# One-hots of the sources kept from the first layer of a graph network: stored there, loaded in the other two

## The chip, the cores and the metric

One Trainium2 chip, of which the kernel uses one core. The metric is the device time of one execution in microseconds (us); less is better.

## What is computed

A graph with 6250 nodes and 206250 edges (each edge in both directions, and a loop at each node), sorted by destination. Two blocks follow each other, each on a normalized copy of x and added to x. The first has three layers; the second is attention over the edges, which the change touches only in the branch for unusual inputs.

```python
for i in range(L):                                   # L = 3
    msg = jax.nn.relu(x[src] + edge_attr)            # 206250 x 128
    aggr = jax.ops.segment_sum(msg, dst, num_segments=N_NODES)
    h = x + aggr
    h = h @ W1[i] + b1[i]
    h = jax.nn.relu(_bn(h, g_mlp[i], be_mlp[i]))
    h = h @ W2[i] + b2[i]
    h = _bn(h, g_out[i], be_out[i])
    if i != L - 1:
        h = jax.nn.relu(h)
    x = h
```

The edges, `src` and `dst` are the same in all three layers; only x differs.

## The kernel before

Edges come in groups of 1024. Two thirds of the groups are taken in **supergroups** of four (4096 edges), M = 34 of them, numbered m; the other third is taken in pairs of single groups ("old" edges), one pair beside each supergroup from m = 1 on.

In the first layer (l = 0) VectorE works out a slot for every edge of a supergroup, so that the edges of one slot tile all have their source in one block of 128 nodes. GpSimd scatters the edge rows, with source and destination in two more columns, to these slots in a DRAM tensor `slots_d`: 32 indirect transfers a supergroup (`scatter`, L731). The slots have first been filled with blanks (`fill`). ScalarE writes the two columns (`pairs`, L956), four times a supergroup, before the eight scatters of each of its four groups. A supergroup has 51 tiles (`TILES`) of 128 slots. The second and third layers read the same slots back (`read_back`, L643) and scatter nothing.

The tiles are taken in 13 **quads** of four tiles, the last of three. For a quad q, in every layer:

- `spread` (TensorE, L1036): brings the sources of a tile, converted to bf16 by `convert` (ScalarE, L950), to all partitions, in `tps`.
- `select` (ScalarE, L939 and L942): makes of it a one-hot, relu(1 - |source - partition|), in `esel`, which has two buffers.
- `gather` (TensorE, L1052): one-hot times the block's rows of x. x is kept in three bf16 parts in `zp`, so there are three matmuls a tile.
- `sum_quad` (VectorE): L830 makes the one-hot of the destinations, L834 adds the edge rows to the gathered ones.
- `relu_quad` (ScalarE, L933).
- `sums` (TensorE, L1063): message times destination one-hot, added up over the supergroup in `wps`.

TensorE's order in a quad is `sums` of quad q - 2, `gather` of q, `spread` of q + 2; ScalarE's is `relu_quad` of q, `select` of q + 2. Written behind certain quads stands other work: `add_supergroup` (L843) behind 3; `messages` of the old edges (VectorE, L851, L859, L862) behind 4 and 8; ScalarE's relu of them (L961) at 5 and 9; their sums `window` (TensorE, L1078) behind 8 and 10; `add_window` (L868) behind 9 and 11. The rows of x for old edges come by 16 indirect transfers of GpSimd a supergroup (`gathers`, L741), started by L862.

SyncE issues the large transfers in program order. In the second and third layers, per supergroup:

```python
if not (isinstance(m, int) and m + 1 >= M):
    sp.wait_ge(s_qa, m * QUADS + QB)       # the supergroup before is added up
    read_back(m + 1, 1 - par)
if not (isinstance(m, int) and m >= OLD):
    old_edges(m)                           # waits for window 0, then for window 1
```

At the start of the second layer it also loads the inputs x into `xres` (L710), which lies in the tile `xden`; in the first layer `xden` holds `eaS`, `blank` and the slot arithmetic. After each layer's sums comes a dense block: two matmuls and two batch norms.

## Time and profile before

| | us |
|---|---|
| median of 3 runs | 7374.66 |
| lowest and highest run | 7374.4, 7378.26 |
| the profiled execution | 7369.91 |
| its span, first to last instruction | 7368.2 |
| TensorE matmul busy, share of the span | 5535.3, 75% |
| TensorE weight load busy | 5008.5, 68% |
| VectorE busy | 4115.6, 56% |
| ScalarE busy | 2985.8, 41% |
| GpSimd busy | 4409.2, 60% |
| mean granted TensorE clock | 0.790 of full speed |

Busy times of a whole span mix stages that have different limits, so they are a table of contents at most: what bounds a stage is read from that stage. A matmul row is pipelined, and fp32 matmuls count as two rows each; weight-load rows don't overlap each other. "Idle before" is the time for which the engine had nothing, and the arrow names what ended it.

### The profile page before, as it was taken

The page shows a single profiled execution, that of the slowest core. Times are in us where ns is not written, and L with a number is a line of the kernel's source. Part 1 is how long each engine was busy: PE and PEld are TensorE (multiplying, and loading weights), DVE is VectorE, ACT ScalarE, POOL GpSimd, SP SyncE. Part 2 cuts the span into 40 slices and gives each one's busy share as a digit, 9 for nine tenths or more (in the row PEclk, how much of TensorE's full clock was granted, in tenths as well). Part 3 has the DMA queues.
Part 4 walks back from the last instruction along what each step waited for, and adds up shares of the span by engine and source line. Part 5 has one row for each costly group of instructions (what it writes and reads, how often), then busy time and mean ns, then how long its engine had stood idle before and what let it go on. Part 6 is the DMA issues. An engine that isn't in the chain of part 4 may idle for free. (4 is left out here: it accounts for less than half of the span.)

```text
span 7368.2 us, 131677 instructions
## 1 busy us (share of the span) xinstructions
PE 5535.3 (75%) x46539; PEld 5008.5 (68%) x46540; DVE 4115.6 (56%) x8551; ACT 2985.8 (41%) x5016; POOL 4409.2 (60%) x4309
## 2 busy tenths in 40 slices
PE   2556555556656889898798989787888888878886
PEld 1555555555555888888688888676777777767773
DVE  5555555555554666666666666614444444444444
ACT  2444444444444877777777777600000000000000
POOL 3777777777773444444244444227777777777740
PEclk8777777777777999999899999856777777777765
DMA  7555555565553544444344444213333333333221
GB/s 171 201 200 191 205 205 204 208 209 193 200 193 115 193 157 172 160 169 157 124 172 159 170 166 163 86 49 80 79 82 83 79 78 79 82 81 81 78 50 35
DMA packets 579329, 1023.64 MB, mean 139 GB/s; under 512 B 205428, under 2 KB 402546, under 8 KB 565830
## 3 DMA queue, kind: packets, MB, share of 16 engines
q1 hardware_dynamic: 415250, 722.87, 28.5%
q0 software_dynamic: 137216, 285.72, 13.5%
q10 hardware_dynamic: 26676, 12.92, 0.6%
q8 instruction: 73, 1.20, 0.1%
q14 instruction: 114, 0.93, 0.0%
HBM read 806.56 MB, written 214.59 MB: 139 GB/s over the span
## 5 line engine op out<-in xcount | busy, mean ns | idle before, releaser
L741 POOL DMA_INDIRECT work<-table,idx x1584 | 1533.8, 968 | 1432.5 <-DVE idx L862 840.3
L1519 POOL DMA_INDIRECT work<-table,idx x1616 | 1679.5, 1039 | 758.1 <-issue 513.8
L1063 PE MATMUL wps<-work 128*128 128x136 f32 x10404 | 1685.9, 310 | 146.0 <-ACT work L933 142.0
L830 DVE TENSOR_TENSOR work<-nps,ring 128x544 f32<-128x544 f32 (+1 forms) x1326 | 943.9, 712 | 1414.0 <-PE wps L1063 1372.5
L1063 PEld LDWEIGHTS wps<-work 128*128 128x128 f32 x10404 | 1461.2, 210 | 194.1 <-ACT work L933 190.9
L731 POOL DMA_INDIRECT slots_d<-xden x1088 | 1178.1, 1083 | 364.2 <-issue 315.8
L933 ACT ACTIVATE work<-work 128x512 f32<-128x512 f32 (+1 forms) x1326 | 813.6, 614 | 1055.2 <-DVE work L834 1042.0
L1052 PE MATMUL nps<-zall,work 128*128 128x128 bf16 (+1 forms) x15606 | 1186.7, 230 | 35.6 <-ACT work L942 3.3
L1052 PEld LDWEIGHTS nps<-zall,work 128*128 128x128 bf16 x15606 | 1027.8, 104 | 128.6 <-ACT work L942 89.6
L942 ACT ACTIVATE work<-work,onec 128x512 bf16<-128x512 bf16 (+1 forms) x1326 | 946.5, 714 | 43.2
L834 DVE TENSOR_TENSOR work<-nps,ring 128x512 f32<-128x512 f32 (+1 forms) x1326 | 898.9, 678 | 102.6 <-PE nps L1052 98.4
L1036 PE MATMUL tps<-identb,work 128*128 128x128 bf16 x5202 | 538.1, 229 | 504.6 <-ACT work L950 493.1
L939 ACT ACTIVATE work<-tps,minus 128x512 bf16<-128x512 f32 (+1 forms) x1326 | 876.6, 661 | 8.2 <-PE tps L1036 8.2
L1740 ACT COPY work<-tps 128x512 f32<-128x512 f32 x202 | 118.4, 586 | 1736.6 <-PE tps L1534 1736.6
L1603 DVE TENSOR_TENSOR ring<-nps,work 128x1024 f32<-128x1024 f32 x202 | 247.4, 1225 | 991.1 <-DMA work<-table,idx 991.0
L1541 PE MATMUL nps<-we,work 128*128 128x256 f32 x1616 | 675.2, 512 | 136.6 <-ACT work L1740 136.6
L1575 PE MATMUL wps<-work 128*128 128x64 f32 x3232 | 591.9, 360 | 187.2 <-issue 128.4
L1078 PE MATMUL nps<-work 128*128 128x64 f32 x3168 | 453.3, 304 | 363.3 <-ACT work L961 224.1
L1036 PEld LDWEIGHTS tps<-identb,work 128*128 128x128 bf16 x5202 | 369.9, 103 | 513.0 <-ACT work L950 464.0
L1575 PEld LDWEIGHTS wps<-work 128*128 128x128 f32 x3232 | 563.6, 270 | 195.4 <-issue 194.7
L1078 PEld LDWEIGHTS nps<-work 128*128 128x128 f32 x3168 | 428.0, 217 | 382.4 <-DVE acc L868 232.1
L1541 PEld LDWEIGHTS nps<-we,work 128*128 128x128 f32 x1616 | 303.3, 234 | 202.2 <-ACT work L1740 202.2
(263 smaller groups left out, 5203.7 us busy)
## 6 DMA issues: line engine op xcount, KB each, us to landing
ring<-slots_d SPq DMA_DIRECT2D x102, 3315.0 KB, 11.0
work<-in_edge_attr SPq DMA_DIRECT2D x195, 512.0 KB
xden<-in_edge_attr SPq DMA_DIRECT2D x136, 512.0 KB, 4.9
slots_d<-xden SPq DMA_DIRECT2D x68, 994.5 KB
work<-in_edge_attr SPq DMA_DIRECT2D x201, 256.0 KB
work<-table,idx POOLq DMA_INDIRECT x3200
slots_d<-xden SPq DMA_DIRECT2D x68, 663.0 KB
slots_d<-xden POOLq DMA_INDIRECT x1088
```

The source lines that it names most:

```text
L731: nc.gpsimd.indirect_dma_start(slots_d, bass.IndirectOffsetOnAxis(ap=sloti[:, par, j * J + c:j * J + c + 1], axis=0), eaS[:, j % 2, c * CW ...
L741: nc.gpsimd.indirect_dma_start(gx[:, s, j * D:(j + 1) * D], None, table, bass.IndirectOffsetOnAxis(ap=idx[:, s, j:j + 1], axis=0),).then_i ...
L830: nc.vector.tensor_tensor(edst[:, i, 0:n, :], iotap.unsqueeze(1).to_broadcast([P, n, SW]), slotted[:, par, q * QT:q * QT + n, D:D + 1].to_ ...
L834: nc.vector.tensor_tensor(emsg[:, i, 0:n * D].rearrange("p (t d) -> p t d", d=D), nps[:, i, 0:n * D].rearrange("p (t d) -> p t d", d=D), s ...
L942: nc.scalar.activation(esel[:, i, 0:n], esel[:, i, 0:n], ACT.Relu, bias=onec[:, 0:1], scale=-1.0).then_inc(s_sel, 1)
L1036: last = nc.tensor.matmul(tps[i][:, t * P:(t + 1) * P], slb[:, par, q * QT + t:q * QT + t + 1].to_broadcast([P, P]), identb[:, :], start=T ...
L1052: last = nc.tensor.matmul(nps[:, i, t * D:(t + 1) * D], esel[:, i, t * P:(t + 1) * P], zp[:, bass.ds(s, 1), k, :].rearrange("p a d -> p (a ...
L1063: last = nc.tensor.matmul(wps[par][:, 0:SW], emsg[:, i, t * D:(t + 1) * D], edst[:, i, t, :], start=(q == 0 and t == 0), stop=(q == QUADS ...
L1078: last = nc.tensor.matmul(nps[:, 2, 0:WIN], ea[:, s, j * D:(j + 1) * D], hot[:, s, j, :], start=(j == 0), stop=(j == J - 1))
L1519: nc.gpsimd.indirect_dma_start(gx[:, s, j * DH:(j + 1) * DH], None, table2, bass.IndirectOffsetOnAxis(ap=idx[:, s, j:j + 1], axis=0)).then ...
L1541: nc.tensor.matmul(nps[:, 2 * s + t // 2, (t % 2) * 2 * D:(t % 2 + 1) * 2 * D], eft[:, s, t * P:(t + 1) * P], we2[:, :, :].rearrange("p a ...
L1575: nc.tensor.matmul(wps[s][:, 0:WIN], msg[:, s, j * D:(j + 1) * D], hot[:, s, j, :], start=(j == 0), stop=(j == J - 1))
```

## The change

In the first layer every one-hot quad that `select` makes is also stored to a new DRAM tensor `onehot_d`, from ScalarE's queue. `select` of a quad now waits until the store from the same `esel` buffer, two quads ago, has landed. In the other two layers there is no `convert`, `spread` or `select`: SyncE loads the one-hots of a whole supergroup in three pieces (quads 0 to 4, 5 to 8, 9 to 12) into `kept`, which takes `xden`'s place, and `gather` reads them there. A piece of the next supergroup is loaded when `gather` is through with the same piece of this one. In these layers `window` 1 stands behind quad 11 in place of 10, and `add_window` 1 behind 12 in place of 11. As `xden` is in use, the inputs x are loaded in the dense block of the last layer. Some semaphores of branches that don't run on these inputs are shared, to make room for the new ones.

```diff
+    onehot_d = nc.dram_tensor("onehot_d", (M * P, TILES * P), BF16).ap()
+        kept, x_e = cut(xden, 0, (TILES, P), BF16)
+        PIECES = (0, 5, 9, QUADS)
...
+                    def one_hots(n, part):
+                        t0, t1 = PIECES[part] * QT, min(TILES, PIECES[part + 1] * QT)
+                        if not (isinstance(n, int) and n == 0):
+                            sp.wait_ge(s_ga, n * QUADS + (QB - QUADS + PIECES[part + 1]))
+                        sp.dma_start(kept[:, t0:t1, :],
+                                     onehot_d[bass.ds(n * P, P), t0 * P:t1 * P].rearrange("p (t e) -> p t e", e=P)
+                                     ).then_inc(s_back[part], 16)
...
                     def other_layer(m, mh, par):
-                        if isinstance(m, int) and m == 0:
-                            return
-                        if not (isinstance(m, int) and m + 1 >= M):
+                        more = not (isinstance(m, int) and m + 1 >= M)
+                        if more and not (isinstance(m, int) and m == 0):
                             sp.wait_ge(s_qa, m * QUADS + QB)
                             read_back(m + 1, 1 - par)
-                        if not (isinstance(m, int) and m >= OLD):
+                        if more:
+                            one_hots(m + 1, 0)
+                            one_hots(m + 1, 1)
+                        if not (isinstance(m, int) and (m == 0 or m >= OLD)):
                             old_edges(m)
+                        if more:
+                            one_hots(m + 1, 2)
...
-                            if q == 11:
+                            if q == (11 if l == 0 else 12):
                                 add_window(m - 1, 1)
...
-                    def select(m, par, q):
+                    def select(m, mh, par, q):
                         i, n = (par + q) % 2, tiles_of(q) * P
                         a.wait_ge(s_sp, m * QUADS + QB + q + 1)
+                        if not (isinstance(m, int) and m == 0 and q < 2):
+                            a.wait_ge(s_keep1[i], mh * (16 * QUADS) + (par * QUADS + q) // 2 * 16)
...
+                        a.wait_ge(s_sel, m * QUADS + QB + q + 1)
+                        a.dma_start(onehot_d[bass.ds(m * P, P), q * QT * P:q * QT * P + n], esel[:, i, 0:n]
+                                    ).then_inc(s_keep1[i], 16)
...
-                            if after is not None:
-                                select(*after)
+                            if l == 0 and after is not None:
+                                m_, par_, q_ = after
+                                select(m_, mh if par_ == par else mh + par, par_, q_)
...
-                        pe.wait_ge(s_sel, m * QUADS + QB + q + 1)
+                        if l == 0:
+                            pe.wait_ge(s_sel, m * QUADS + q + 1)
+                        elif q in PIECES:
+                            pe.wait_ge(s_back[PIECES.index(q)], m * 16 + ((l - 1) * M * 16 + 16))
...
-                            if after is not None:
+                            if l == 0 and after is not None:
                                 spread(*after)
...
-                            if not begin and q == 10:
+                            if not begin and q == (10 if l == 0 else 11):
                                 window(m - 1, 1)
```

TensorE, second layer, inside the loop over supergroups, from the spread behind quad 8 on; before:

```order
L1036 MATMUL tps<-identb,work 128x128 x4
L1069 REGISTER_ALU
L1074 ISA
L1078 MATMUL nps<-work 128x64 x8
L1063 MATMUL wps<-work 128x136 x4
L1046 REGISTER_ALU
L1052 MATMUL nps<-zall,work 128x128 x12
L1036 MATMUL tps<-identb,work 128x128 x4
...
L1036 MATMUL tps<-identb,work 128x128 x3
L1072 REGISTER_ALU
L1078 MATMUL nps<-work 128x64 x8
```

The same place of the changed kernel (L1108 is L1078's line there, L1093 is L1063's, L1082 is L1052's):

```order
L1108 MATMUL nps<-work 128x64 x8
L1089 REGISTER_ALU
L1093 MATMUL wps<-work 128x136 x4
L1082 MATMUL nps<-zall,xden 128x128 x12
L1089 REGISTER_ALU
L1093 MATMUL wps<-work 128x136 x4
L1082 MATMUL nps<-zall,xden 128x128 x12
L1089 REGISTER_ALU
L1093 MATMUL wps<-work 128x136 x4
L1082 MATMUL nps<-zall,xden 128x128 x12
L1102 REGISTER_ALU
L1108 MATMUL nps<-work 128x64 x8
```

Three pairs of `sums` and `gather` now stand between the two windows where two stood, and no spread.

ScalarE, first layer, inside the loop, one quad and the start of the next with the waits of each; before:

```order
L933 ACTIVATE work<-work 128x512 [waits s_qa]
L938 REGISTER_ALU
L939 ACTIVATE work<-tps,minus 128x512 [waits s_sp]
L942 ACTIVATE work<-work,onec 128x512 [waits s_abs]
L954 ISA
L955 ISA [waits s_slot]
L956 COPY xden<-xden 128x8x2 [waits s_el0]
```

And in the changed kernel (L951, L960, L963 and L980 are L933, L939, L942 and L956 there):

```order
L951 ACTIVATE work<-work 128x512 [waits s_qa]
L957 REGISTER_ALU
L959 REGISTER_ALU [waits s_sp]
L960 ACTIVATE work<-tps,minus 128x512 [waits s_keep10]
L963 ACTIVATE work<-work,onec 128x512 [waits s_abs]
L966 ISA [waits s_sel]
L966 DMA onehot_d<-work 128x512
L978 ISA
L979 ISA [waits s_slot]
L980 COPY xden<-xden 128x8x2 [waits s_el0]
```

Behind each select there is a wait for its end and a transfer, and ahead of it a wait for an older transfer.

SyncE, second layer, inside the loop, one supergroup of the changed kernel (L650 is the read-back, L665 a piece of one-hots, L293 the old edges; before, the L664 and L665 rows were not there):

```order
L650 ISA [waits s_qa]
L650 DMA ring<-slots_d 128x6630
L664 ISA
L665 ISA [waits s_ga]
L665 DMA xden<-onehot_d 128x2560
L664 REGISTER_ALU
L665 ISA [waits s_ga]
L665 DMA xden<-onehot_d 128x2048
L657 REGISTER_ALU
L293 ISA [waits s_win0]
L293 DMA work<-in_edge_attr 128x1024
```

The wait for `gather` of quad 8 now stands ahead of the wait for window 0, and the third piece behind the edges of window 1.

## Rows read from the trace of the kernel before

**Rows 1.** Third layer: PE, PEld, DVE, ACT, POOL busy; PEclk, DMA share, GB/s
```profile
3700.00:4600.00 900.00, 808.44 (x9156) 774.42 (x9157) 594.45 (x1002) 699.05 (x1140) 424.49 (x435) 0.96 0.46 165
```
**Rows 2.** Timeline: second windows' weight loads, third layer (start, us, engine, line)
```profile
3712.51 1.81 PEld L1078 LDWEIGHTS nps<-work 128*128 128x128 f32 x13 [2.03 <-issue]
...
4045.57 1.53 PEld L1078 LDWEIGHTS nps<-work 128*128 128x128 f32 x13 [2.03 <-issue]
...
4077.57 1.65 PEld L1078 LDWEIGHTS nps<-work 128*128 128x128 f32 x13 [2.03 <-issue]
...
4575.42 1.75 PEld L1078 LDWEIGHTS nps<-work 128*128 128x128 f32 x15 [2.03 <-issue]
```
**Rows 3.** Groups by line, 3700 to 4600 us: busy, mean ns, idle before
```profile
L741 POOL DMA_INDIRECT work<-table,idx x435 | 424.5, 976 | 475.8 <-DVE idx L862 354.2 <-issue 121.6
...
L1063 PEld LDWEIGHTS wps<-work 128*128 128x128 f32 x2769 | 362.7, 198 | 44.2 <-ACT work L933 44.1
...
L1052 PEld LDWEIGHTS nps<-zall,work 128*128 128x128 bf16 x4143 | 258.8, 100 | 27.4 <-ACT work L942 18.5
...
L1078 PEld LDWEIGHTS nps<-work 128*128 128x128 f32 x864 | 104.4, 197 | 54.9 <-issue 54.9
```
**Rows 4.** Timeline, TensorE's weight loads: a steady quad, and sums after messages
```profile
4025.48 0.70 PEld L1052 LDWEIGHTS nps<-zall,work 128*128 128x128 bf16 x12
...
4026.14 0.27 PEld L1036 LDWEIGHTS tps<-identb,work 128*128 128x128 bf16 x4
...
4026.36 1.00 PEld L1063 LDWEIGHTS wps<-work 128*128 128x128 f32 x8
...
4027.33 0.73 PEld L1052 LDWEIGHTS nps<-zall,work 128*128 128x128 bf16 x12
...
4033.03 0.99 PEld L1063 LDWEIGHTS wps<-work 128*128 128x128 f32 x8 [1.00 <-ACT work L933]
```
**Rows 5.** Timeline: the last quads of the third layer, without spread
```profile
4709.44 1.00 PEld L1063 LDWEIGHTS wps<-work 128*128 128x128 f32 x8
...
4711.09 1.00 PEld L1063 LDWEIGHTS wps<-work 128*128 128x128 f32 x8
```
**Rows 6.** Busy time by stretches of one microsecond; PEclk is third from the end
```profile
4001.00:4002.00 1.00, 0.83 (x15) 0.66 (x12) 0.74 (x2) 1.00 (x2) 0.70 (x1) 1.00 0.23 66
...
4015.00:4016.00 1.00, 1.00 (x9) 0.93 (x8) 0.28 (x1) 0.00 (x0) 0.95 (x1) 0.50 0.60 201
```
**Rows 7.** Groups by line, 1200 to 1900 us, first layer
```profile
L731 POOL DMA_INDIRECT slots_d<-xden x352 | 382.3, 1086 | 107.3 <-issue 102.7 <-ACT xden L956 4.6
...
L741 POOL DMA_INDIRECT work<-table,idx x168 | 160.3, 954 | 51.2 <-issue 51.2
...
L933 ACT ACTIVATE work<-work 128x512 f32<-128x512 f32 (+1 forms) x143 | 88.7, 620 | 201.0 <-DVE work L834 198.9 <-issue 0.7
```
**Rows 8.** Timeline of one supergroup in the first layer
```profile
1394.19 0.29 ACT L950 CAST work<-ring 128x51 bf16<-128x51 f32 x1 [8.78 <-DMA ring<-slots_d]
...
1402.65 0.72 ACT L942 ACTIVATE work<-work,onec 128x512 bf16<-128x512 bf16 x1
...
1405.92 0.67 ACT L939 ACTIVATE work<-tps,minus 128x512 bf16<-128x512 f32 x1
...
1430.61 0.19 ACT L956 COPY xden<-xden 128x16 f32<-128x16 f32 x1
...
1433.58 1.21 POOL L731 DMA_INDIRECT slots_d<-xden  x1 [0.30 <-issue]
```
**Rows 9.** Transfers: time to landing of edge loads; one line's issues (ns min/median/max)
```profile
xden<-in_edge_attr SPq DMA_DIRECT2D x136, 512.0 KB, 4.9
...
L972 ACTq DMA_DIRECT2D table<-ring x39: 254/367/1173, 112.5 to 3595.4; - x39
```
**Rows 10.** SyncE's issues of x (timeline), and a dense block by stretches
```profile
2381.66 23.43 SPq L710 DMA_DIRECT2D xden<-in_x  x13
...
2335.00:2380.00 45.00, 28.01 (x55) 11.71 (x56) 31.10 (x60) 18.92 (x30) 0.20 (x1) 0.80 0.02 6
```

More of the change, by code:

```diff
@@ L546, in gnn_program @@
         s_sel = sem("s_sel")
+        s_keep1 = [sem(f"s_keep1{i}") for i in range(2)]
+        s_back = [sem(f"s_back{i}") for i in range(3)]
         s_abs = sem("s_abs")
@@ L703, in _ @@
                         read_back(0, 0)
+                        for part in range(3):
+                            one_hots(0, part)
                         old_edges(0)
                         weights()
[L706 to L710 removed]
                         sp.wait_ge(s_tab, (l + 1) * ROWS * 16)
@@ L990, in iteration @@
                                 pairs(m + 2, par, 1)
-                            if not end and q == (10 if l == 0 else 8):
+                            if l == 0 and not end and q == 10:
                                 convert(m + 1, mh + par, 1 - par)
@@ L1017, in _ @@
                         pairs(1, 1, 1)
-                    convert(0, 0, 0)
-                    select(0, 0, 0)
-                    select(0, 0, 1)
+                    if l == 0:
+                        convert(0, 0, 0)
+                        select(0, 0, 0, 0)
+                        select(0, 0, 0, 1)
                     by_supergroup(a, iteration)
@@ L1144, in _ @@
                     flag = flag_on(sp)
+                    if l == L - 1:
+                        sp.wait_ge(s_io, 14)
+                        for c in range(CH):
+                            for t, k, n, rows_ in node_rows(x, c):
+                                sp.dma_start(xres[0:n, t:t + k, :], rows_).then_inc(s_x, 16)
+                        sp.wait_ge(s_x, 2 * ROWS * 16)
+                    sp.nop(nofuse=True)
                     with sp.If(flag > 0):
@@ L1782, in _ @@
                     with sp.Fori(0, G) as g:
-                        sp.wait_ge(m_row, (g + 1) * (16 * J))
+                        for h in range(2):
+                            sp.wait_ge(g_row[h], (g + L * G + 1) * (8 * J))
                         sp.dma_start(by_group(mx_d, g), lg[:, :, :].rearrange("p j h -> p (j h)")
@@ L1795, in _ @@
                     with p.Fori(0, G) as g:
-                        p.wait_ge(m_idx, g + 1)
+                        p.wait_ge(g_idx, g + (L * G + 1))
                         p.nop(nofuse=True)
@@ L1884, in _ @@
                 a.nop(nofuse=True)
-        h_load, h_msg, h_hot, h_win, h_acc, h_zero = (
-            sem(f"h_{x}") for x in ("load", "msg", "hot", "win", "acc", "zero"))
+        h_hot, h_win, h_acc, h_zero = (sem(f"h_{x}") for x in ("hot", "win", "acc", "zero"))
         with nc.Block() as block:
```

60 lines of the change are left out of this document (29 added, 31 removed).

## The prediction

> **What bounds the kernel now.** I read the busy table by stretches first, to find the stages; then the groups by line of one stage at a time; then the timeline of one supergroup in each stage; and the one-microsecond clock rows last. The first layer runs from about 175 to 2335 us, the other two from about 2409 to 3510 and 3620 to 4715 us, the rest is the attention part and is not touched.
>
> In the third layer [rows 1] TensorE has its weight loads busy 774 of 900 us, VectorE 594, ScalarE 699, GpSimd 424. A supergroup's second window stands at 3712.51 and 26 supergroups later at 4575.42 [rows 2], so one supergroup takes 862.9 / 26 = 33.19 us. The weight-load row is the one that I add up, because its operations don't overlap each other: 774.4 busy + 44.2 + 27.4 + 54.9 idle [rows 3] = 900.9, so those three groups hold all of TensorE's idle time. Per supergroup (900 / 33.19 = 27.1 of them) that is 1.63 us in front of the sums, waiting for ScalarE's relu, 1.0 in front of the gather, most of it for the select (18.5 / 27.1 = 0.68), and 2.03 in front of the second window. TensorE is the bound, with these three waits.
>
> One steady quad [rows 4]: gather from 4025.48, spread from 4026.14, sums from 4026.36, next gather at 4027.33. So gather 0.66, spread 0.22, sums 0.97 to 1.00, together 1.85 to 1.88. A quad without spread exists in this trace, at the very end of the third layer: sums begin at 4709.44 and the next at 4711.09 [rows 5], 1.65 apart, at full clock.
>
> The clock: of the 26 distances between second windows 7 are 32.0 us (4045.57 to 4077.57 is one, [rows 2]) and the other 19 are 33.6, by which the sum 7 x 32.0 + 19 x 33.6 = 862.4 comes out. In each of the 19, the granted clock falls to 0.50, the level of 1.2 GHz in place of 2.4, shortly after the 2.03 us of idleness ahead of the second window, and comes back [rows 6]. A dip costs 33.6 - 32.0 = 1.6 us.
>
> The first layer is another case. Over 1200 to 1900 us GpSimd's two groups are busy 382.3 + 160.3, and idle 107.3 + 51.2, all but 4.6 of it the issue of the next one [rows 7]: 701 of 700 us. GpSimd never stops there; TensorE, VectorE and ScalarE follow it.
>
> **The change, layers two and three.** What goes: spread (51 one-column-wide broadcasts against the identity), both halves of select and the convert. On TensorE spread is 0.22 us a quad, 12.75 quads' worth of tiles: **-2.80** per supergroup. The gather's wait for select goes: **-0.68**.
>
> Window. It is moved behind one more quad. Take G, the start of gather 8. The trace gives the chain for its twin at quad 4: gather at 4027.33, and the sums that need the message-laden VectorE's next quad at 4033.03 [rows 4], G + 5.70. The relu of the edges (1.04 us) follows, so its messages are there at about G + 6.75. TensorE without spread reaches the moved window after gather 8, window 0 (104.4 / 27.1 / 2, at most 1.93, about 1.8 at full clock), sums 7, gather 9, sums 8, gather 10, sums 9, gather 11: 4 x 0.66 + 3 x 1.00 + 1.8 = G + 7.4. It doesn't wait: **-2.03**. At its old place it would have come at G + 5.8 and waited 1.0, so the move is worth 1 us of that. VectorE's addition of the window is behind quad 12, where nothing waits for it.
>
> What grows is the wait that spread has covered. At quad 4 the same chain ends at G + 5.70 and doesn't shorten, as it is VectorE's and ScalarE's. TensorE then has gather 4, sums 3, gather 5, sums 4, gather 6 = 3 x 0.66 + 2 x 1.00 = 3.98, where it had 3 x 0.22 more. So the wait of 1.00 in [rows 4] becomes about 1.70. At quad 8 window 0 covers it (3.98 + 1.8 = 5.78). Two small ones I estimate at 0.3 each: VectorE's and ScalarE's loop over two quads comes to about 3.4 us, against 2 x 1.65, and the supergroup's addition is in front of quad 4. Together 2.3 where 1.63 was: **+0.67**.
>
> Sum: 33.19 - 2.80 - 0.68 - 2.03 + 0.67 = **28.35 us**. I leave the clock in it as it is, 19 dips in 26: the 1.70 us in one piece at quad 5 replaces the 2.03 at the window, and is nearly as long. That is 4.84 saved, 33 times in each of two layers, 319 us. The first supergroup of a layer has no windows and saves 2.8; ahead of it the first select pair (0.67 + 0.72, [rows 8]) and two spreads (0.44) are gone, 1.8. Twice 4.6 is 9. Total 328.
>
> Transfers there. One supergroup's one-hots are 128 x 6528 x 2 bytes = 1.67 MB. Now 165 GB/s use a share of 0.46 [rows 1], so full engines move 359 GB/s; 5.5 MB a supergroup become 7.1 MB, 20 us of 28.4. Each piece is asked for when TensorE has finished with the piece before in the same place, and needed 8 or 9 quads (13 us) later. The read-back ahead of the first piece (3.4 MB, 9.5 us at that rate) is issued some five quads earlier; 512 KB have been seen to land in 4.9 us [rows 9]. I take nothing. If that cover went, a piece would be late by its own 1.8 us or so, three times a supergroup: at most 66 x 5.4 = 356, which would eat the gain. GpSimd needs 16 gathers x (0.976 + 0.28) = 20 us of 28.4, and waits 354.2 / 27.1 = 13 us now [rows 3]; 8 remain. VectorE's 594 / 27.1 = 21.9 fits too.
>
> **The change, first layer.** Thirteen stores of 128 KB per supergroup go on ScalarE's queue. Each waits for its own select to finish and is issued in 0.37 us [rows 9]; and select of quad q waits for the store of quad q - 2. Queued behind both on ScalarE are the next relu, on which TensorE's sums wait, and the two pair copies (L956), on which GpSimd's scatters wait. What counts is the path to the last pair copy, after quad 8's select. It ends now at 1430.80, and the first scatter that needs it, the 25th of the supergroup's 32, starts at 1433.58 [rows 8]: 2.8 us of slack. Read-back landed at 1394.19, so eleven quads lie in 36.4 us. Were nothing absorbed, 11 x 0.43 = 4.7 us would leave GpSimd 1.9 late, 34 times, +65 us. But ScalarE idles 201.0 us in front of relu in 11 supergroups [rows 7], 18 each, waiting for VectorE with its long slot operations; only some three quads in this path are back to back on ScalarE. I take about 1 us of delay, within the slack: **0**. A gain is excluded, because GpSimd's 48 transfers are untouched.
>
> The store's landing is not in the trace. From below it may be as good as hidden; from above, 4.9 us for four times the bytes [rows 9]. The tightest gap between a select's end and the select after next is 1403.37 to 1405.92, 2.55 us [rows 8]. With 4.9 the warm quads would each be late, some 3 to 4 us by the last pair copy, 1 to 2 beyond the slack: +34 to +68 us. I take some 2.3, nearer to a small transfer. The Trainium skill (DMA: Bandwidth & Descriptors, Anatomy of one DMA) gives about 2.0 us fixed plus bytes over 436 GB/s, which by that page would be 2.3 us for 128 KB and leave the sum as it is; no row here shows it.
>
> **The residual x** is loaded in the last layer's dense block instead of at layer two's start. SyncE's issuing took 23.4 us [rows 10]; such a block takes some 40 us, with the transfer engines at a share of 0.02. Nothing. If that cover were too short, it would cost what hangs over, under 10 us.
>
> The profiled execution took 7369.9 us (span 7368.2), 4.8 under the median of the runs. 7369.9 - 328 = 7042 on its scale; on that of the runs about **7045**.
>
> **Rivals.**
> B. The clock stays up: no idle piece reaches 2 us any more. For it: waits of 1.0 us at quad 5 are not followed by a dip now. Against: 1.70 is close to 2.03. It gives 66 x 19/26 x 1.6 = 77 less, 6968.
> C. The first layer is late by 1 to 2 us a supergroup, through the store's landing or the issue: 7079 to 7113. For it, a slack of only 2.8.
> D. More dips: one each supergroup is 66 x 7/26 x 1.6 = 28 more, 7073; a second one each time 106 more, 7179. For it, TensorE gets shorter work around waits that stay. The Trainium skill (TensorE: Matmul & The Clock Gate, A second HAM failure mode) says that micro-idles between groups of matmuls can make the clock oscillate. Against: with weight loads busy 0.66 of a microsecond behind the relu wait, the clock stayed full [rows 6].
> E. Slower than before, by one mechanism: ScalarE sits waiting for each store. For eleven quads in 5.5 pairs to take 36.4 + 2.8 + 328/34 = 48.9 us, a pair must take 8.9, so with 1.4 of select and 0.4 of issue a store must land in 7.1 us or more. From there on the kernel is slower; at 8 us it would be 5.5 x 0.9 x 34 = 168 over, 7540. Against: four times the bytes land in 4.9.
>
> **Chances.** A, the forecast, 7045 (its own range 7025 to 7068): 0.58. B 0.15, C 0.13, D 0.09, E 0.03, no difference 0.02 (late pieces that eat the gain just so). The range reaches to B and takes in C and the mild part of D: 6955 to 7130. No change is within 0.2% (15 us), about what the measurement can tell. Faster 0.95, same 0.02, slower 0.03.
>
> **What would show it.** In layers two and three: a supergroup of 28.4 us (27.1 to 28.4 by the dips); quads of 1.65 to 1.70; no idle time in front of the window; one wait of about 1.7 for relu at quad 5; no waits of TensorE for a transfer. In the first layer: GpSimd idle for issue only, some 63.5 us a supergroup as now. It is wrong if GpSimd waits for L956, if gathers wait for the one-hots, or if the wait at quad 5 is another size.

## The result

| | us | ratio to the kernel before, 95% interval |
|---|---|---|
| before, median of 4 runs | 7374.53 | |
| changed, median of 4 runs (6981.72 to 6988.86) | 6984.98 | 0.9474, 0.9457 to 0.949 |
| forecast (range 6955 to 7130) | 7045 | |

The profiled execution took 6986.11 us (span 6984.3), against 7369.91: 383.8 less. The forecast was 328 less. The time lies in the range, and 60 us under the forecast, near rival B (6968).

### The profile page after: what moved, and what is told of

The parts are those of the page before. It is cut to its first block and busy times, and to the rows that moved or that the text cites. A ratio compares the mean times of both kernels' runs of the same rounds, so it can differ in the third digit from the quotient of the medians.

```text
span 6984.3 us, 125037 instructions
## 1 busy us (share of the span) xinstructions
PE 5249.7 (75%) x43071; PEld 4733.0 (68%) x43072; DVE 4077.3 (58%) x8551; ACT 1922.8 (28%) x3180; POOL 4412.3 (63%) x4309
## 5 line engine op out<-in xcount | busy, mean ns | idle before, releaser
L1093 PE MATMUL wps<-work 128*128 128x136 f32 x10404 | 1624.7, 302 | 206.6 <-ACT work L951 192.7
L1093 PEld LDWEIGHTS wps<-work 128*128 128x128 f32 x10404 | 1394.4, 202 | 278.4 <-ACT work L951 228.5
L951 ACT ACTIVATE work<-work 128x512 f32<-128x512 f32 (+1 forms) x1326 | 822.0, 620 | 1627.3 <-DVE work L852 1550.1
L1082 PE MATMUL nps<-zall,xden 128*128 128x128 bf16 (+1 forms) x10404 | 727.3, 219 | 11.5 <-DVE zall L893 11.5
L1615 PEld LDWEIGHTS wps<-work 128*128 128x128 f32 x3232 | 568.9, 273 | 183.4 <-issue 182.8
L1082 PEld LDWEIGHTS nps<-zall,xden 128*128 128x128 bf16 x10404 | 657.2, 98 | 27.9 <-DVE zall L893 12.1
L1108 PE MATMUL nps<-work 128*128 128x64 f32 x3168 | 443.8, 300 | 244.1 <-ACT work L985 238.6
L1108 PEld LDWEIGHTS nps<-work 128*128 128x128 f32 x3168 | 423.5, 215 | 250.9 <-issue 235.7
L1062 PE MATMUL tps<-identb,work 128*128 128x128 bf16 x1734 | 190.4, 238 | 499.2 <-ACT work L974 499.2
L1062 PEld LDWEIGHTS tps<-identb,work 128*128 128x128 bf16 x1734 | 131.0, 108 | 507.5 <-ACT work L974 471.0
L1082 PE MATMUL nps<-zall,work 128*128 128x128 bf16 (+1 forms) x5202 | 431.5, 242 | 37.1 <-ACT work L963 13.9
L1584 PEld LDWEIGHTS tps<-wea,work 128*128 128x128 f32 x1616 | 385.8, 239 | 76.1
## 6 DMA issues: line engine op xcount, KB each, us to landing
slots_d<-xden SPq DMA_DIRECT2D x68, 994.5 KB
```

The lines of the kernel that those rows point to most:

```text
L951: nc.scalar.activation(emsg[:, i, 0:n], emsg[:, i, 0:n], ACT.Relu).then_inc(s_qr, 1)
L1082: last = nc.tensor.matmul(nps[:, i, t * D:(t + 1) * D], sources, zp[:, bass.ds(s, 1), k, :].rearrange("p a d -> p (a d)"), start=(k == 0), ...
L1093: last = nc.tensor.matmul(wps[par][:, 0:SW], emsg[:, i, t * D:(t + 1) * D], edst[:, i, t, :], start=(q == 0 and t == 0), stop=(q == QUADS ...
L1108: last = nc.tensor.matmul(nps[:, 2, 0:WIN], ea[:, s, j * D:(j + 1) * D], hot[:, s, j, :], start=(j == 0), stop=(j == J - 1))
L1584: last = nc.tensor.matmul(tps[s][:, 2 * t * H:2 * (t + 1) * H], eft[:, s, t * P:(t + 1) * P], wea[:, :, :].rearrange("p a h -> p (a h)"), ...
L1615: nc.tensor.matmul(wps[s][:, 0:WIN], msg[:, s, j * D:(j + 1) * D], hot[:, s, j, :], start=(j == 0), stop=(j == J - 1))
```

## The profile after

First the busy times by stretches, as in [rows 1]: the third layer, then the first.

```profile
3700.00:4300.00 600.00, 557.71 (x6340) 542.08 (x6336) 471.20 (x816) 217.92 (x332) 342.10 (x355) 1.00 0.73 263
...
1200.00:1900.00 700.00, 404.79 (x3704) 369.40 (x3704) 401.54 (x675) 301.99 (x501) 542.16 (x518) 0.78 0.66 228
```

The granted clock of the third layer is 1.00 where it was 0.96. ScalarE has gone from 699 of 900 us to 218 of 600, and the transfer share from 0.46 to 0.73. GpSimd is as busy in the first layer as before, 542 of 700.

The second windows, as in [rows 2], 22 supergroups apart:

```profile
3672.68 1.86 PEld L1108 LDWEIGHTS nps<-work 128*128 128x128 f32 x16
...
4271.36 1.75 PEld L1108 LDWEIGHTS nps<-work 128*128 128x128 f32 x15
```

(4271.36 - 3672.68) / 22 = **27.21 us** a supergroup, where [rows 2] gave 33.19. And no idle time stands behind either row: the window never waits. The groups of 3700 to 4300 us, as in [rows 3]:

```profile
L1093 PEld LDWEIGHTS wps<-work 128*128 128x128 f32 x2245 | 279.7, 190 | 52.8 <-ACT work L951 38.9 <-issue 12.7
...
L1082 PEld LDWEIGHTS nps<-zall,xden 128*128 128x128 bf16 x3371 | 212.3, 98 | 5.1
L1108 PEld LDWEIGHTS nps<-work 128*128 128x128 f32 x720 | 83.9, 192 | 0.0
```

600 / 27.21 = 22.05 supergroups. TensorE idles 52.8 / 22.05 = 2.4 us a supergroup in front of the sums, 0.2 in front of the gather, 0 in front of the windows. Of the 2.4, the profile puts 38.9 / 22.05 = 1.76 down to relu; the 12.7 us under "issue" (0.58 a supergroup) stand in front of the sums of quad 0. There is no wait for a transfer in these rows. The steady quad, the longest stop that is left, at quad 5, and a longer one of those at quad 0 (timeline, weight loads, as in [rows 4]; the last row is from an earlier supergroup):

```profile
3817.44 1.00 PEld L1093 LDWEIGHTS wps<-work 128*128 128x128 f32 x8
...
3819.10 0.99 PEld L1093 LDWEIGHTS wps<-work 128*128 128x128 f32 x8
...
3825.91 0.99 PEld L1093 LDWEIGHTS wps<-work 128*128 128x128 f32 x8 [1.67 <-ACT work L951]
```
```profile
3734.40 0.99 PEld L1093 LDWEIGHTS wps<-work 128*128 128x128 f32 x8 [0.91 <-issue]
```

A quad takes 1.66 us (3817.44 to 3819.10), the stop at quad 5 is 1.67. The one at quad 0 is 0.91 and 0.32 by turns. One microsecond of the stop at quad 5, as in [rows 6]: TensorE's rows show 0.09 busy, the clock stays at full speed.

```profile
3825.00:3826.00 1.00, 0.09 (x1) 0.09 (x1) 1.00 (x3) 0.77 (x2) 0.70 (x2) 1.00 0.93 364
3826.00:3827.00 1.00, 1.00 (x9) 0.98 (x10) 0.43 (x1) 1.00 (x2) 0.93 (x1) 1.00 0.64 244
```

The first layer. Its last addition of a supergroup (VectorE, timeline), before and then after:

```profile
2334.73 0.30 DVE L843 TENSOR_TENSOR acc<-wps,acc 128x136 f32 x1 [1.71 <-PE wps L1063]
```
```profile
2352.41 0.30 DVE L861 TENSOR_TENSOR acc<-wps,acc 128x136 f32 x1 [1.71 <-PE wps L1093]
```

It ends **17.7 us later**. The last such addition of the third layer goes from 4715.10 to 4330.40: from the one to the other lie 2380.4 us before and 1978.0 after, 402.4 less. What follows takes 2653.1 and 2653.9, so the load of x in the last dense block costs nothing. 17.7 - 402.4 + 0.8 = -383.9, which is the whole difference.

Where the 17.7 are. GpSimd's timeline has the first scatter that waits long for a pair copy, before and then after:

```profile
193.54 0.96 POOL L731 DMA_INDIRECT slots_d<-xden  x1 [14.63 <-ACT xden L956]
```
```profile
198.28 0.97 POOL L749 DMA_INDIRECT slots_d<-xden  x1 [19.71 <-ACT xden L980]
```

And the group of the scatters over the whole first layer (100 to 2400 us), before and then after:

```profile
L731 POOL DMA_INDIRECT slots_d<-xden x1088 | 1178.1, 1083 | 364.2 <-issue 315.8 <-ACT xden L956 30.4 <-DVE xden L816 17.9
```
```profile
L749 POOL DMA_INDIRECT slots_d<-xden x1088 | 1184.4, 1089 | 368.8 <-issue 323.8 <-ACT xden L980 27.0 <-DVE xden L834 17.9
```

The wait in the first supergroup is 5.1 longer, the 1088 scatters are 6.3 longer in sum (1.5 more in the gathers). The last scatter starts at 2292.17 where it started at 2280.43, and from there to the last addition it is 60.2 in place of 54.3: 5.9 more, for the last supergroup, which GpSimd doesn't pace. TensorE's clock has a part in these 5.9. The last second window of the layer, and a microsecond of the lower clock behind it, before and then after:

```profile
2325.64 1.86 PEld L1078 LDWEIGHTS nps<-work 128*128 128x128 f32 x16 [1.87 <-issue]
...
2330.00:2331.00 1.00, 1.00 (x8) 1.00 (x7) 0.47 (x1) 0.00 (x0) 0.00 (x0) 0.50 0.00 0
```
```profile
2341.72 3.49 PEld L1108 LDWEIGHTS nps<-work 128*128 128x128 f32 x16 [2.39 <-issue]
...
2346.00:2347.00 1.00, 1.00 (x6) 1.00 (x6) 0.00 (x0) 0.00 (x0) 0.00 (x0) 0.50 0.00 0
```

By the rows of one microsecond the dip lasted 3.4 us before and 6.8 after, and from the start of this window to the last addition it is 9.1 us before and 10.7 after: 1.6 of the 5.9.

In the middle no wait is added: over 1200 to 1900 us GpSimd waits for pair copies 1.8 us, against 4.6 in [rows 7]. And why the first supergroup is late stands in the timeline; the first row is a fill of blanks that SyncE issues, the second the first store's issue, on ScalarE's queue:

```profile
174.78 0.65 SPq L636 DMA_DIRECT2D slots_d<-xden  x1
...
175.42 0.41 ACTq L966 DMA_DIRECT2D onehot_d<-work  x1
...
183.41 0.69 ACT L960 ACTIVATE work<-tps,minus 128x512 bf16<-128x512 f32 x1 [5.03 <-DMA onehot_d<-work]
184.13 0.72 ACT L963 ACTIVATE work<-work,onec 128x512 bf16<-128x512 bf16 x1
184.88 0.34 ACTq L966 DMA_DIRECT2D onehot_d<-work  x1
185.27 0.63 ACT L951 ACTIVATE work<-work 128x512 f32<-128x512 f32 x1 [0.41 <-ACT work L963]
```

The third select waits 5.03 us for the first store, which took 183.41 - 175.42 = 8.0 us from its issue to landing. And a store keeps ScalarE from the next relu for 0.41 us. Selects waited for stores only 10 times in the whole layer, 12.7 us in sum.

## The experiments

Two questions. Where did 60 us beyond the forecast come from: did the clock's dips go with the stop ahead of the second window (theory 1), or with something else that the change took away, as spread or select (theory 2)? And what did the first layer's loss consist of? Two more kernels aim at the 1.67 us that are left. Each ratio is to runs of the kernel before that were taken with it; "over" and "under" the changed kernel go by its median of 6985.

### The window alone moved

```diff
 # the kernel before
-                            if q == 11:
+                            if q == (11 if l == 0 else 12):
                                 add_window(m - 1, 1)
-                            if not begin and q == 10:
+                            if not begin and q == (10 if l == 0 else 11):
                                 window(m - 1, 1)
```

> The kernel before, with nothing changed but that in layers two and three the second window stands behind quad 11 in place of 10 (and its addition behind quad 12). Spread, select and convert stay, nothing is stored or loaded. Theory 1, the clock's dips belong to the 2.03 us stop ahead of the second window: the stop is gone, the granted clock is 1.00 in both layers, a supergroup goes from 33.19 to about 33.19 - 2.03 - 19/26 x 1.6 = 30.0 us, the kernel 66 x 3.2 = 211 us under the kernel before (about 7163). Theory 2, the dips come from something else that the change took away (the spread's short matmuls, the wait for the select): they stay in some 19 of 26 supergroups, only the stop is saved, 66 x 2.03 = 134 us (about 7240).

Measured: 7176.37 us against 7367.63, ratio 0.9739 (0.9724 to 0.9754), 191 us less. The third layer by a stretch and by the group of the sums, and in the timeline two second windows, 19 supergroups apart:

```profile
3700.00:4300.00 600.00, 568.35 (x6695) 543.03 (x6695) 430.83 (x731) 511.71 (x833) 307.37 (x317) 1.00 0.51 182
...
L1063 PEld LDWEIGHTS wps<-work 128*128 128x128 f32 x2017 | 251.6, 190 | 34.0 <-ACT work L933 31.5 <-issue 2.4
```
```profile
3670.59 1.53 PEld L1078 LDWEIGHTS nps<-work 128*128 128x128 f32 x13 [0.19 <-issue]
...
4246.49 1.64 PEld L1078 LDWEIGHTS nps<-work 128*128 128x128 f32 x14 [0.16 <-issue]
```

The clock is 1.00 with spread and select as they were. A supergroup takes 30.31 us: 2.88 less than 33.19, more than the stop of 2.03 that was in it; 66 x 2.88 = 190. This speaks for theory 1, which expected 30.0 and 211. Of the missing 0.3, the stop still takes 0.19 or 0.16, and 0.12 more (2.4 us in 19.8 supergroups) is a wait in front of the sums that the kernel before did not have.

### The window earlier: a longer stop, without spread

```diff
 # the changed kernel
-                            if q == (11 if l == 0 else 12):
+                            if q == (11 if l == 0 else 10):
...
-                            if not begin and q == (10 if l == 0 else 11):
+                            if not begin and q == (10 if l == 0 else 9):
```

> The changed kernel, with the second window of layers two and three behind quad 9 in place of 11 (its addition behind quad 10). One-hots are loaded as in the changed kernel, nothing is spread. TensorE should reach that window some 2.6 us before its messages are there (gather 8, window 0, sums 7, gather 9 end 4.1 us behind the start of gather 8, the messages come 6.75 behind it). Theory 1 (dips belong to a stop of 2 us or more there): the clock falls again to 0.50 in most supergroups; time 66 x (2.6 + about 1.2) = 250 us over the changed kernel, about 7235, less what the later waits give back. Theory 2 (the dips belonged to spread or select): the clock stays at 1.00, and only the stop is paid, 66 x 2.6 = 172, about 7157 at most.

Measured: 7330.3 us, ratio 0.9947 (0.9932 to 0.9962), 345 over the changed kernel. The second window in the timeline, the first and the last row 17 supergroups apart:

```profile
3696.51 1.64 PEld L1108 LDWEIGHTS nps<-work 128*128 128x128 f32 x14 [2.74 <-issue]
...
3956.55 2.58 PEld L1108 LDWEIGHTS nps<-work 128*128 128x128 f32 x16 [2.75 <-issue]
...
4249.16 1.86 PEld L1108 LDWEIGHTS nps<-work 128*128 128x128 f32 x16 [2.75 <-issue]
```

By stretches, the microsecond in which the stop of the middle row ends, and one 2 us later:

```profile
3956.00:3957.00 1.00, 0.44 (x4) 0.45 (x5) 0.00 (x0) 0.32 (x1) 0.89 (x1) 1.00 0.69 250
3958.00:3959.00 1.00, 1.00 (x7) 1.00 (x6) 0.00 (x0) 0.00 (x0) 0.69 (x2) 0.50 0.05 12
```

The dips are back, in a kernel without spread, select or convert: the mean clock of 3700 to 4300 us is 0.92. A supergroup takes (4249.16 - 3696.51) / 17 = 32.51 us, 5.3 more than 27.21. The stop is 2.75 of it (2.6 expected); the other 2.55 lie behind it, twice what theory 1 had put. From 3690 to 4290 us the rows of one microsecond show 19 dips, one behind each stop, of 3.4 or of 6.8 us (10 and 9 of them), 5.0 in the mean; work that takes double for 5.0 us loses 2.5. So theory 1 had the sign and the place, and half the price of a dip: 250 us expected, 345 measured.

### The window back behind quad 10

```diff
 # the changed kernel
-                            if q == (11 if l == 0 else 12):
+                            if q == 11:
...
-                            if not begin and q == (10 if l == 0 else 11):
+                            if not begin and q == 10:
```

> The changed kernel with one part undone: in layers two and three the second window stands behind quad 10 again, its addition behind 11. TensorE should stop there for 2.75 - 1.65 = 1.1 us a supergroup (2.75 is the stop measured with the window behind quad 9, one quad earlier). Theory 1 (a stop of 2.0 to 2.8 us is followed by a fall of the clock, one of 1.7 or less is not): the granted clock stays at 1.00, a supergroup is 27.2 + 1.1 = 28.3 us at most, the time up to 66 x 1.1 = 73 us over the changed kernel, 7058. Theory 2 (any stop at this place, right behind window 0 and a quad, brings the clock down): 0.96 and 33 to 77 us more, 7090 to 7135.

Measured: 7057.68 us, ratio 0.9576 (0.9562 to 0.9591), 73 over the changed kernel, as theory 1 said (7058). In the timeline two second windows, 20 supergroups apart, and by stretches a microsecond in which the clock did fall:

```profile
3668.33 1.75 PEld L1108 LDWEIGHTS nps<-work 128*128 128x128 f32 x15 [1.09 <-issue]
...
4234.72 1.41 PEld L1108 LDWEIGHTS nps<-work 128*128 128x128 f32 x12 [1.09 <-issue]
```
```profile
3699.00:3700.00 1.00, 1.00 (x6) 0.92 (x6) 0.00 (x0) 0.00 (x0) 0.69 (x2) 0.50 0.32 98
```

28.32 us a supergroup, 1.11 more than 27.21, about the stop of 1.09. But the clock did not stay at 1.00, as theory 1 had it: 2 of the 20 show a dip (29.6 us in place of 28.2). So the move behind quad 11 is worth 73 us without spread. "Not followed by a dip" is a matter of how often: 2.75 us brings one each time, 2.03 in 19 of 26 before, 1.09 (with the 1.67 us at quad 5 beside it) in 2 of 20, and the 1.67 alone, in the changed kernel, in none of the 22 supergroups from 3673 to 4271 us. Over both layers, with 66 such windows, the granted clock falls 46 times in the kernel before, 2 times here (in the second layer never) and not once in the changed kernel.

### One-hots not loaded again

```diff
 # the changed kernel, layers two and three
-                        if more:
-                            one_hots(m + 1, 0)
-                            one_hots(m + 1, 1)
...
-                        if more:
-                            one_hots(m + 1, 2)
...
-        pe.wait_ge(s_back[PIECES.index(q)], m * 16 + ((l - 1) * M * 16 + 16))
+        pe.wait_ge(s_back[PIECES.index(q)], (l - 1) * 16 + 16)
```

> The changed kernel, but only the one-hots of the first supergroup are loaded in layers two and three, and used for all others (so sources are gathered wrongly): 33 x 3 loads of 0.5 to 0.67 MB a layer are gone, 1.67 MB a supergroup. Theory 1 (the transfers are hidden): within 10 us of the changed kernel, about 6985. Theory 2 (they slow the loop, by late pieces or by the indirect gathers that share the engines): 50 us or more under it, 1.5 us of each of 66 supergroups.

Measured: 6977.96 us (6976.3 to 6983.07), ratio 0.9472 (0.9458 to 0.9487), that of the changed kernel being 0.9474. The third layer:

```profile
3700.00:4300.00 600.00, 557.70 (x6344) 542.03 (x6341) 471.75 (x817) 218.85 (x333) 341.36 (x354) 1.00 0.57 202
```

TensorE's and GpSimd's rows are those of the changed kernel to 0.1 and 0.7 us, with the transfer share down from 0.73 to 0.57. The transfers are hidden, as theory 1 said.

### The stores alone

```diff
 # the changed kernel: first layer kept; layers two and three as before the change
-                            if l == 0 and after is not None:
-                                spread(*after)
+                            if after is not None:
+                                spread(*after)
...
+                        if l > 0:
+                            return
                         a.wait_ge(s_sel, m * QUADS + QB + q + 1)
                         a.dma_start(onehot_d
...
```

> The first layer of the changed kernel (each quad's one-hots are stored from ScalarE's queue, each select waits for the store of two quads before) with layers two and three of the kernel before (spread, select, convert, window behind quad 10; no one-hot is loaded). Theory 1, the first layer's loss is the stores': it ends 17 to 18 us later than in the kernel before, and the kernel takes about 17 us more, 7392; layers two and three take 1100 us each as before, with the dips. Theory 2, the loss comes from elsewhere (the loads' code, the layout in memory): the time is within 5 us of the kernel before.

Measured: 7383.09 us, ratio 1.0021 (1.0012 to 1.0031), 15.5 us over the kernel before, with an interval of 9 to 23. In the timeline, GpSimd's first long wait and the last addition of the first layer:

```profile
197.64 0.97 POOL L742 DMA_INDIRECT slots_d<-xden  x1 [18.98 <-ACT xden L975]
...
2346.63 0.30 DVE L854 TENSOR_TENSOR acc<-wps,acc 128x136 f32 x1 [1.71 <-PE wps L1084]
```

The first layer ends 11.9 us later, 4.35 of them in the first supergroup's wait (18.98 for 14.63) and 7.2 behind the last scatter (from 2285.12 to the last addition it is 61.5, before 54.3). Between the scatter above and the last one lie 2087.5 us, and 2086.9 before. In the changed kernel, with the same stores, these are 2093.9, so its 7 us more in the middle are not explained by the stores. So theory 1 holds: the loss is the stores', and it lies at the two ends.

### Smaller stores, and twice as many

```diff
 # the stores alone; first kernel: 8 KB a store
-    a.dma_start(onehot_d[bass.ds(m * P, P), q * QT * P:q * QT * P + n], esel[:, i, 0:n]
+    a.dma_start(onehot_d[bass.ds(m * P, P), q * QT * P:q * QT * P + 32], esel[:, i, 0:32]
                 ).then_inc(s_keep1[i], 16)
 # second kernel: two stores of 64 KB (waits on s_keep1 count 32 for 16)
+    for o in (0, n // 2):
+        a.dma_start(onehot_d[bass.ds(m * P, P), q * QT * P + o:q * QT * P + o + n - n // 2],
+                    esel[:, i, o:o + n - n // 2]).then_inc(s_keep1[i], 16)
```

> As store_only (13 stores a supergroup in the first layer, layers two and three as in the kernel before), but each store takes only 32 of a quad's 512 columns: 8 KB in place of 128 KB, as many issues and waits. store_only was 15.5 us (interval 9 to 23) over the kernel before, its first layer ended 11.9 us later. Theory 1 (the loss is 0.41 us of ScalarE behind each select, where no slack covers it: the first supergroup and the last): it stays, 10 us or more. Theory 2 (the loss is the bytes: stores that land late in the first supergroup, 3.56 and 2.35 us of wait in the trace of store_only, and engines shared with GpSimd's scatters): under 6 us is left.

Measured: 7377.4 us, ratio 1.0015 (1.0006 to 1.0024), 4 to 18 us over the kernel before. The last addition of the first layer is at 2340.61, 5.9 later than before and 6.0 earlier than with whole stores; GpSimd's first wait stays, 19.18. The first store and the select that waits for it, in the timeline:

```profile
176.47 0.42 ACTq L961 DMA_DIRECT2D onehot_d<-work  x1
...
183.60 0.69 ACT L953 ACTIVATE work<-tps,minus 128x512 bf16<-128x512 f32 x1 [4.16 <-DMA onehot_d<-work]
```

With 8 KB it lands after 7.1 us, with 128 KB in the kernel with the stores alone after 6.5: this wait is not one for bytes. At the other end, the last second window and a microsecond behind it, with whole stores and then with small ones:

```profile
2335.90 3.14 PEld L1099 LDWEIGHTS nps<-work 128*128 128x128 f32 x16 [2.40 <-issue]
...
2338.00:2339.00 1.00, 1.00 (x6) 1.00 (x6) 0.00 (x0) 0.00 (x0) 0.00 (x0) 0.50 0.28 92
```
```profile
2333.18 1.86 PEld L1099 LDWEIGHTS nps<-work 128*128 128x128 f32 x16 [2.40 <-issue]
...
2335.00:2336.00 1.00, 1.00 (x11) 0.98 (x11) 0.00 (x0) 0.00 (x0) 0.00 (x0) 1.00 0.15 24
```

The stop is the same, but here the clock did not fall. From the window's start to the last addition it is 10.7 us with whole stores and 7.4 with small ones, so 3.3 of the 6.0 lie in this stretch, where the clock fell in the one and not in the other. The two ratios overlap too. This kernel decides for neither theory: it rules the bytes out for the first wait, and says nothing on them for the rest of the loss.

> As store_only, but each quad's one-hots are stored by two transfers of 64 KB, so that ScalarE issues 26 in a supergroup in place of 13; the same bytes. Theory 1 (issue time): 0.34 us more a quad, the last pair copy of a supergroup 11 x 0.34 = 3.7 us later at most; in the first supergroup and in the last this is paid (+4 and +2 to 4), between them the slack of 2.8 us begins to give out: 10 to 60 us over store_only. Theory 2 (bytes): within 5 us of store_only.

Measured: 7488.18 us, ratio 1.0167 (1.0153 to 1.0181): 105 over the stores alone, more than the 10 to 60 expected. GpSimd's scatters over the first layer:

```profile
L742 POOL DMA_INDIRECT slots_d<-xden x1088 | 1174.2, 1079 | 477.1 <-issue 318.7 <-ACT xden L976 140.5 <-DVE xden L827 17.9
```

And in ScalarE's timeline the issue of two stores, and a relu behind two:

```profile
200.09 0.82 ACTq L962 DMA_DIRECT2D onehot_d<-work  x2
...
2422.78 0.63 ACT L944 ACTIVATE work<-work 128x512 f32<-128x512 f32 x1 [0.90 <-ACT work L956]
```

Waits for pair copies are 140.5 us, where they were 27.2 with the stores alone (30.4 before): that is the 105. Two issues keep ScalarE from the next relu for 0.90 us, where one took 0.41. These 0.49 us more a quad (0.34 expected) have used up the slack of 2.8 us that [rows 8] gave, and then each supergroup pays 3.2 ((2389.63 - 2285.12) / 33, the starts of the last scatters of the two kernels). The changed kernel stands close to that edge.

### The store one quad later

```diff
 # the changed kernel: order in a quad was relu_quad, select, store
+                            last = shifted(m, par, q, 1)
+                            if l == 0 and last is not None:
+                                keep(*last)          # the store of quad q + 1
                             if l == 0 and after is not None:
                                 ...                  # select of quad q + 2
```

> The changed kernel, with the store of a quad's one-hots issued one quad later, behind the next relu and ahead of the next select, so that ScalarE doesn't wait for the end of its own select before it issues. Same stores. Theory 1 (the first layer's 15 us are the 0.34 us of issue, in places where ScalarE is the bound: first supergroup and last): less than 5 us is won. Theory 2 (they are the wait for the select's end, or relus queued behind it): 10 us or more is won, the first layer ends near 2337 as before the change.

Measured: 6976.06 us (6969.21 to 6988.4), ratio 0.9468 (0.9455 to 0.948): not told apart from the changed kernel, and the first layer's last addition is at 2352.06 for 2352.41. Less than 5 us is won, as theory 1 said, but this doesn't show its cause. The edit takes away one wait and lengthens another: the store is issued one quad later, so the select that waits for it comes one quad behind it and no longer two. What the first halves of the selects (L960) waited for, over the first layer:

```profile
  DMA onehot_d<-work: 116.0, 94
```

116.0 us in 94 places, where it was 12.7 in 10. Whether the wait for the end of the select costs anything by itself stays open.

### The messages in pieces: the fastest version

```diff
 # the changed kernel, layers two and three, VectorE
-                            if q == 4:
-                                messages(m - 1, 0)
-                            if q == 8:
-                                messages(m - 1, 1)
-                            if q == 9:
+                            if l > 0 and q in (2, 6):
+                                messages(m - 1, q // 6, (0,))    # comparison
+                            if l > 0 and q in (4, 8):
+                                messages(m - 1, q // 8, (1,))    # first half of the addition
+                            if l > 0 and q in (5, 9):
+                                messages(m - 1, q // 9, (2,))    # second half, index copy
+                            if q == (9 if l == 0 else 10):
                                 add_window(m - 1, 0)
```

> The changed kernel, with VectorE's message work of layers two and three in three pieces: comparison behind quads 2 and 6, first half of the addition behind 4 and 8, second half with the index copy behind 5 and 9, the first window's addition behind quad 10. Same operations, none added. Theory 1, the 1.67 us stop ahead of sums 5 is VectorE's 2.05 us of messages in one piece: each piece of 0.6 to 0.8 us is about covered by the 0.34 us that VectorE has spare in a quad, the stop falls to under 0.7 us, the relu waits from 2.4 to about 1.0 us, a supergroup from 27.2 to about 25.8; 66 x 1.4 = 90 us under the changed kernel, about 6895. Theory 2, the loop is bound by ScalarE's edge relu or by the transfers (7.1 MB in 25.8 us would be a share of 0.77): less than 30 us.

Measured: **6914.72 us** (6912.17 to 6916.41), ratio 0.9385 (0.9371 to 0.94), 70 under the changed kernel; 90 were expected. In the timeline of the weight loads two second windows, 21 supergroups apart, what is left of the stop in the middle of a supergroup, and a stop at quad 0:

```profile
3681.05 1.86 PEld L1118 LDWEIGHTS nps<-work 128*128 128x128 f32 x16
...
3740.72 0.99 PEld L1103 LDWEIGHTS wps<-work 128*128 128x128 f32 x8 [0.92 <-issue]
...
3934.53 0.99 PEld L1103 LDWEIGHTS wps<-work 128*128 128x128 f32 x8 [0.46 <-ACT work L961]
...
4230.65 1.53 PEld L1118 LDWEIGHTS nps<-work 128*128 128x128 f32 x13
```

Where 1.67 stood there is 0.46, a supergroup takes 26.17 us, and 66 x (27.21 - 26.17) = 69. This is theory 1. The longest stop is now the one at quad 0, 0.92 or 0.32 by turns as in the changed kernel.

> As spread_messages, with VectorE's comparison for the windows behind quads 0 and 7 in place of 2 and 6. Same work. Theory 1 (what TensorE still waits for in layers two and three is VectorE's lag, 0.68 + 0.30 + 0.68 + 0.85 + 0.68 us of extra work behind quads 2 to 6 against 0.34 spare a quad): the 0.46 us stop ahead of sums 6 goes, a supergroup falls from 26.13 to about 25.6, 35 us under spread_messages, about 6880. Theory 2 (what is left is ScalarE's and the semaphores'): within 10 us of spread_messages.

The edit is `q in (0, 7)` and `q // 7` for `(2, 6)` and `q // 6`. Measured: 6922.75 us (6913.47 to 6929.09), ratio 0.9394 (0.938 to 0.9408): nothing won, and theory 1 of this run has fallen. The 0.46 us stand there again. The timeline, TensorE's weight loads and then VectorE, suggests why a wider spacing buys nothing:

```profile
3919.34 0.99 PEld L1103 LDWEIGHTS wps<-work 128*128 128x128 f32 x8 [0.46 <-ACT work L961]
...
3924.01 0.73 DVE L848 TENSOR_TENSOR work<-nps,ring 128x544 f32<-128x544 f32 x1 [1.48 <-PE wps L1103]
```

VectorE waits 1.48 us for sums, 4.7 us behind a place where sums waited for relu, which follows VectorE. The likely reading is that its buffers are two, so it can't work ahead while TensorE is in the window, and spare time of one quad is not carried to the next. No kernel here tests that.

## Why the prediction was right, and where it failed

**The supergroup.** The sum 33.19 - 2.80 - 0.68 - 2.03 + 0.67 = 28.35 still holds 19/26 x 1.6 = 1.17 us of dips. Without them it is 27.18; measured are 27.21. Its signs came out: quads of 1.66 (1.65 forecast), no idle time in front of the window, one wait at quad 5 of 1.67 (1.70), waits in front of the sums of 2.4 in all (2.3), no wait for a transfer. The rest of the 2.4 is not split as forecast: some 0.6 at quad 0 and 0.1 at quad 4, where 0.3 was put at each. The parts were not each measured alone, but the window's was: 66 x 2.88 us with spread, 1.09 a supergroup without it (1.0 forecast for the old place). Two of the stage ends that the prediction names are some 20 us off: the second layer's sums end at 3529.7 and the third layer's begin near 3600. Nothing was worked out from them.

**The step that failed** is "I leave the clock in it as it is, 19 dips in 26: the 1.70 us in one piece at quad 5 replaces the 2.03 at the window, and is nearly as long." Nearly as long was not alike. The clock was at 1.00 throughout; 66 x 1.17 = 77 us were in that step. The three kernels with the window moved tie the dips to the stop ahead of it: they go with spread in place, and come back without spread. The evidence was in the trace before: a stop of 1.00 at quad 5, followed by no dip, and one of 2.03, followed by one in 19 of 26. Between two such points I took the one that left the sum alone. Length alone does not settle a single case either: at the end of the first layer a stop of 1.87 us was followed by a dip in the kernel before, and one of 2.40 with small stores was not. The Trainium skill (TensorE: Matmul & The Clock Gate, A second HAM failure mode), which spoke for rival D, more dips, has micro-idles make the clock oscillate. Here the trace agrees for stops of 2.03 and 2.75 us, and not for 1.67: not one dip more was seen.

**The first layer** was put at 0 and cost 17.7 us in the profile, 15.5 by the kernel with the stores alone. "About 1 us of delay, within the slack" was right in the steady part, where GpSimd waited no longer than before. It left out the two ends, where nothing covers ScalarE: the first supergroup (5.1 us) and the last one (5.9). In the first one it was mostly the store's landing, taken as some 2.3 us without a row: it was 8.0 for the first store, and two selects waited 5.03 and 1.12 us. That the prediction's 4.7 us of issues, for the case "were nothing absorbed", comes near the 5.1 is chance. In the last one relus stood 0.41 us behind eight of the selects, one select waited 2.08 for a store, and the longer dip took 1.6. Elsewhere selects hardly waited.

The Trainium skill (DMA: Bandwidth & Descriptors, Anatomy of one DMA) has a fit for transfers on GpSimd's path; taken over to this size it gives an estimate of 2.3 us. The trace does not agree for the first store from ScalarE's queue: 8.0 us, and 7.1 for one of 8 KB. An edge load of 512 KB and a fill of 994.5 KB were issued in the 1.3 us ahead of it; that they held it up is not shown.

The remaining 6 us are in the indirect transfers' own times. The scatters took 1180.5 to 1189.5 us in the kernels above whose first layer is that of the changed kernel, and 1175.7 with the stores alone, so this share stays open.

**The rest.** One-hot transfers hidden: shown, by leaving them out. x loaded in the dense block at no cost: 0.8 us. Together: 7045 - 77 + 17 = 6985.

**Rivals.** B, the clock stays up, came true at a chance of 0.15. C happened at the two ends of the first layer alone, instead of 34 times; the kernel with split stores shows what it would have been. D and E did not come, though one store took 8.0 us, past the 7.1 that E wants of all.

## What to carry to other kernels

Where the clock dips behind a stop that recurs, price the dip with the stop: here taking away 2.03 us of idleness gave 2.88 a supergroup, and putting in 2.75 cost 5.3. If a change removes the stop, forecast the clock from the longest stop that will be left, and look in the trace for stops of about that length; where there is none between, both cases belong in the sum. Work given to an engine with slack is free in the steady state only: look at the first and at the last turn of the loop by themselves, and there count both the work and the landing of what is waited for (5.1 and 5.9 us here). And check how near the slack is to its end (here twice the issues turned 15 us into 118: 7488.18 - 7369.97). In a loop with two buffers, break a helper's burst of work into pieces behind several steps.

## What was not expected of the hardware

- Behind stops of 2.75 us TensorE's clock stayed at 1.2 GHz, half of full speed, for 3.4 or for 6.8 us, and such a dip cost 2.55 us on average; behind 2.03 us it was 3.4 each time, and 1.6.
- Stores of 8 KB (64 bytes a row) were waited for as much as those of 128 KB: selects waited 35.9 us in 21 places with them, and 32.0 in 20 in the kernel with the stores alone. Between two kernels with the same stores it differs as much (12.7 in 10 in the changed one). So the bytes do not rule the landing here; what does was not settled.
- Issuing a store costs ScalarE 0.34 us on its queue, and 0.41 from the end of the select to the next relu.
